# Moving the softmax row maxima into the queries: four wide transposes and four transfers per unit in place of sixteen narrow transposes and two copies

## The chip, the cores and the metric

The kernel runs on one core of a Trainium2 chip. The metric is the device time in microseconds of one execution of the whole program; lower is better. PE is TensorE (matmuls and transposes), PEld its weight loads, DVE is VectorE, ACT is ScalarE, POOL is GpSimd and SP is SyncE, which here only issues transfers.

## The reference

One transformer block on 2048 tokens of width 256: causal attention with 16 query heads and 4 key heads of size 16, then a feed-forward part with 16 experts, of which each token uses two, and a shared expert. The change touches the attention alone.

```python
Q = (x @ Wq.T).reshape(B, T, N_Q_HEAD, HEAD_SIZE).transpose(0, 2, 1, 3)
K = (x @ Wk.T).reshape(B, T, N_KV_HEADS, HEAD_SIZE).transpose(0, 2, 1, 3)
...
Qg = Q.reshape(B, N_KV_HEADS, GROUP, T, HEAD_SIZE)
scores = jnp.einsum('bkgtd,bksd->bkgts', Qg, K) * scale
scores = jnp.where(causal, scores, jnp.finfo(scores.dtype).min)
attn = jax.nn.softmax(scores, axis=-1)
out = jnp.einsum('bkgts,bksd->bkgtd', attn, V)
```

## The kernel before

The queries are cut into four chunks c of 512 tokens, and the four heads that share a key head g are worked on together. A pair (c, g) is a **unit** u; there are 16, in the order of chunks 0, 2, 3, 1 (`UNITS`). A unit has one **step** per block of 128 keys that the causal mask leaves: 4 for each unit of chunk 0 (steps 0 to 15), 12 for chunk 2 (16 to 63), 16 for chunk 3 (64 to 127), 8 for chunk 1 (128 to 159). The last four steps of a unit are on the diagonal and cover 512, 384, 256 and 128 queries.

A step computes scores with the keys on the partitions and the queries along the row: two pairs of matmuls (`score`, line 1353), one exponential on ACT for each pair (line 739) straight out of PSUM, and the products with the values (`values`, line 1369). The softmax maximum is subtracted inside the score matmul. Queries and keys are stored as 96 rows of bf16 parts, and three more rows follow: in the queries `Qs` they hold minus the row maximum, split into three bf16 parts (rows 96 to 98, `KROW` to `SROW`), in the keys they are ones.

So a unit's maxima must be known, and stand in `Qs`, before its first score. They are made by a second pass over the same products:

- `max`, called a maximum below: PE multiplies 128 queries of one head with up to 512 keys (line 1326), and DVE reduces the result to one number per query (line 1037, or line 1041 on the diagonal, followed by a short read of an accumulator). A unit has 16 rows of queries, so 16, 48, 64 or 32 of them.
- `split`: when a unit's last maximum is there, DVE takes the maximum over the key blocks (line 1049), and five small POOL operations split it into three bf16 parts, in `M3` (named `M` in the trace).
- `shift`, in two halves: PE transposes eight 128 x 3 pieces of `M3` into a PSUM bank (line 1334), and DVE copies the 3 x 1024 numbers into rows 96 to 98 of two heads of `Qs` (line 1056). The first score of the unit waits until the second half is copied.

`max`, `shift`, and the transposes and projections of finished units (`turn`, `turn_out`, `project`, `turn_x`, `logits`) share three PSUM banks in turn (`BANK`). PE writes the next one only when DVE has released what stood in that bank, counted by `ring_used`.

The order of all this is one list, `ORDER`, made by `engine_order()` (line 74), and each engine's program walks it. Steps have a length of 1, and less on the diagonal. The maxima of a unit are spread so that its last one is due `AHEAD` lengths before the unit's first step; a `shift` follows its `split` by `TO_SHIFT`, the second half by `APART` more. The first units' maxima are done while the queries are still being transposed (`stack`). The score of a step is issued one step ahead:

```python
    for m, (u, j) in enumerate(STEPS):
        take_later(start[m], ("shift", STEPS[m + 1][0]) if more and STEPS[m + 1][1] == 0 else ())
        if more:
            order.append(("score", m + 1, 0))
        take_maxima(start[m], q, u)
        if m:
            order.append(("values", m - 1, 0))
```

SP's queue loads the inputs at the start, then waits for the last score and loads the experts' weights.

Of the kernel before, what the change touches and what calls it, by code (L numbers as in the profile page):

```python
# [7 lines left out]
BF16 = mybir.dt.bfloat16  # L8
I32 = mybir.dt.int32
U32 = mybir.dt.uint32  # L10
ALU = mybir.AluOpType
# [3 lines left out]
P = 128  # L15
# [15 lines left out]
SCALE = D ** -0.5  # L31
PSLOT = 3
DEEP = 5
RBANKS = 3
# [39 lines left out]
def engine_order():  # L74
# [19 lines left out]

    AHEAD = 3.0
    TO_SHIFT, APART = 1.0, 0.7
    TO_TURN, TO_PROJECT, TO_NORM, BETWEEN = 2.0, 3.5, 7.5, 1.5
# [16 lines left out]
    def take_piece(now):  # L114
        nonlocal taken
        order.append(("max", taken))
        taken += 1
        u = PIECES[taken - 1][0]
        if taken == PIECES_TO[u]:
            order.append(("split", u))  # L120
            later.append((now + TO_SHIFT, ("shift", u, 0)))
            later.append((now + TO_SHIFT + APART, ("shift", u, 1)))

# [113 lines left out]
def program(nc, x, wqkv, wp, rope, wgate, wgu, wdn, wsgu, wsdn, out):  # L237
    with ExitStack() as ctx:
        def sb(name, shape, dt=F32):
            return ctx.enter_context(nc.sbuf_tensor(name, shape, dt))  # L240
# [61 lines left out]
        identb = sb("identb", [P, P], BF16)  # L302
        maskq = sb("maskq", [P, 2 * CW - P])
        unread = sb("unread", [P, 2, CW])
# [3 lines left out]
        nd2 = sb("nd2", [P, DEEP, GH, CT])  # L308
        M3 = sb("M3", [P, DEEP, GH, CT, 4], BF16)
        OT = sb("OT", [P, CW])  # L310
        rden = sb("rden", [P, CT, GH])
        attn = sb("attn", [P, CT, C])
# [99 lines left out]
        neg_step = sem("neg_step")  # L412
        m3_ready = sem("m3_ready")
        s_ready = sem("s_ready")
        exp_done = sem("exp_done")
# [52 lines left out]
        def _(sp):  # L468
# [8 lines left out]
            sp.dma_start(wsdn_sb[:, 0:SH - 1, :], wsdn[0:(SH - 1) * P, :].rearrange("(k p) n -> p k n", p=P)).then_inc(ffn_w, 16)  # L477
            sp.dma_start(wsdn_sb[0:SREST, SH - 1, :], wsdn[(SH - 1) * P:, :]).then_inc(ffn_w, 16)
            sp.wait_ge(s_ready, 2 * len(STEPS))
            sp.dma_start(wgu_sb, wgu).then_inc(expert_w, 16)  # L480
# [23 lines left out]
        def _(pool):  # L504
# [38 lines left out]
            for e in ORDER:  # L543
# [8 lines left out]
                elif e[0] == "split":  # L552

                    u, b = e[1], e[1] % DEEP
                    pool.wait_ge(neg_ready, u + 1)
                    if u >= DEEP:
                        pool.wait_ge(ring_ready, 1 + USE["shift", u - DEEP, 1])
                    pool.tensor_copy(M3[:, b, :, :, 0], neg[:, b]).then_inc(neg_step, 1)  # L558
                    pool.wait_ge(neg_step, 4 * u + 1)
                    pool.tensor_tensor(nd1[:, b], neg[:, b], M3[:, b, :, :, 0], ALU.subtract).then_inc(neg_step, 1)  # L560
                    pool.wait_ge(neg_step, 4 * u + 2)
                    pool.tensor_copy(M3[:, b, :, :, 1], nd1[:, b]).then_inc(neg_step, 1)
                    pool.wait_ge(neg_step, 4 * u + 3)
                    pool.tensor_tensor(nd2[:, b], nd1[:, b], M3[:, b, :, :, 1], ALU.subtract).then_inc(neg_step, 1)
                    pool.wait_ge(neg_step, 4 * u + 4)
                    pool.tensor_copy(M3[:, b, :, :, 2], nd2[:, b]).then_inc(m3_ready, 1)
                    splits += 1
                elif e[0] == "values" and e[2] == 0 and e[1] in DIAG:

                    m = e[1]  # L570
                    u, j = STEPS[m]
                    lo = P * (j - CT * UNITS[u][0])
                    pool.wait_ge(exp_done, 2 * m + 2)
                    pr = probs[:, m % PSLOT, :, lo:lo + P]
                    pool.affine_select(out=pr, in_=pr, compare_op=ALU.is_ge, fill=0.0, base=0,  # L575
                                       pattern=[[0, GH], [1, P]], channel_multiplier=-1).then_inc(masked, 1)
# [180 lines left out]
        def _(dve):  # L757
# [249 lines left out]
            for e in ORDER:  # L1007
# [43 lines left out]
                elif e[0] == "shift":  # L1051

                    _, u, h = e
                    c, g = UNITS[u]
                    h0 = GH * g + 2 * h
                    dve.tensor_copy(Qs[KROW:SROW, h0:h0 + 2, CW * c:CW * c + CW],
                                    bank[KROW:SROW, :].bitcast(BF16).rearrange("p (h t) -> p h t", h=2)
                                    ).then_inc(ring_used, 1)
                elif e[0] == "turn":
# [118 lines left out]
        def _(pe):  # L1178
# [127 lines left out]
            for e in ORDER:  # L1306
# [21 lines left out]
                elif e[0] == "shift":  # L1328
                    _, u, h = e
                    pe.wait_ge(m3_ready, u + 1)  # L1330
                    rows = bank[KROW:SROW, :].bitcast(BF16)
                    for q in range(2):
                        for r in range(CT):
                            t = pe.transpose(rows[:, (CT * q + r) * P:(CT * q + r + 1) * P],  # L1334
                                             M3[:, u % DEEP, 2 * h + q, r, 0:MROW], identb[:, :])
                    t.then_inc(ring_ready, 1)
                elif e[0] == "score":
# [10 lines left out]
                    if j == 0 and h == 0:  # L1348
                        pe.wait_ge(ring_used, USE["shift", u, 1] + 1)
                    if m:  # L1350
# [173 lines left out]
```

## Time and profile before

| | us |
|---|---|
| median of 3 timed executions (806.67 to 809.01) | 808.63 |
| span of the profiled execution, first to last instruction | 807.3 |
| preparation, up to the first score | 0 to 106 |
| attention, first to last score | 106 to 592 |
| feed-forward | 592 to 807 |

The profile gives no time of its own for the profiled execution beside its span, which lies 1.3 us under the median and inside the timed executions' spread. A busy PE in these tables includes the ends of pipelined matmuls, so successive matmuls overlap in the record.

### The profile page before, as it was taken

To read this page: it belongs to the slowest core of one execution; us is meant where nothing else is said; L and a number is where in the kernel's file an instruction comes from. 1 tells how busy PE (TensorE), PEld (TensorE's weight loads), DVE (VectorE), ACT (ScalarE), POOL (GpSimd) and SP (SyncE) were. 2 spreads that over 40 slices of the span, in tenths; PEclk is the share of its full clock that TensorE was granted. 3 is DMA by queue.
4 is the path that set the end of the run, shared out by engine and by line. 5 is a ranking of instruction groups with operands and counts; after the bars stand their busy time and mean duration, and the time that the engine had idled before them with its cause. 6 is when DMAs were issued, how large, how long until landed. Compare 5 with 4: busy or idle time off the path is not lost.

```text
span 807.3 us, 15286 instructions
## 1 busy us (share of the span) xinstructions
PE 743.0 (92%) x5437; PEld 377.4 (47%) x5438; DVE 585.6 (73%) x1566; ACT 428.3 (53%) x638; POOL 161.1 (20%) x262
## 2 busy tenths in 40 slices
PE   5587789999999999999999999999999999999993
PEld 4365533343343333433333333343457667777772
DVE  7877889888989898898888877777315844444427
ACT  1678755455756666577566666657653312222220
POOL 4000131201010101010010100111110047777730
PEclk8887899999999999999999999999999999999996
DMA  5000000000000000000000000000067013333327
GB/s 201 1 1 1 1 1 1 1 2 1 1 27 2 2 1 2 1 1 1 28 1 1 2 1 1 2 1 1 28 276 164 18 54 99 102 104 104 98 91 273
DMA packets 14626, 34.26 MB, mean 42 GB/s; under 512 B 2283, under 2 KB 8907, under 8 KB 14347
## 3 DMA queue, kind: packets, MB, share of 16 engines
q1 hardware_dynamic: 7939, 18.99, 7.1%
q0 software_dynamic: 4512, 12.33, 5.0%
q10 hardware_dynamic: 2112, 2.10, 0.8%
q8 instruction: 40, 0.66, 0.3%
q14 instruction: 23, 0.19, 0.1%
HBM read 23.05 MB, written 10.35 MB: 41 GB/s over the span
## 4 chain that ended last, share of the span: by engine, by line
PE 78%; DVE 11%; ACT 4%; issue 4%; DMA 1%; POOL 1%; SPq 0%; DVEq 0%; POOLq 0%; ACTq 0%
PE ps L1369 18%; PE ps L1326 16%; PE ps L1353 13%; PE ps L1446 7%; PE ps L1479 5%; PE ps L1254 3%; PE ps L1198 2%; PE ps L1302 2%; PE ps L1292 2%; PE ps L1334 2%; PE ps L1394 2%; PE ps L1217 2%; DVE part L1037 2%; DVE unread L1041 2%; PE ps L1432 1%
## 5 line engine op out<-in xcount | busy, mean ns | idle before, releaser
L739 ACT ACTIVATE probs<-ps 128x1024 f32<-128x1024 f32 (+3 forms) x320 | 282.6, 897 | 181.2 <-PE ps L1353 180.4
L1037 DVE TENSOR_REDUCE part<-ps 128x1 f32<-128x512 f32 x384 | 256.1, 688 | 42.3 <-PE ps L1326 38.6
L1326 PE MATMUL ps<-big 96*128 96x512 bf16 (+3 forms) x640 | 215.0, 359 | 13.0 <-DVE part L1041 6.3
L1369 PE MATMUL ps<-probs,V 128*32 128x256 f32 (+1 forms) x2304 | 178.2, 381 | 3.0 <-ACT OT L715 2.2
L1353 PE MATMUL ps<-big 99*128 99x512 bf16 (+3 forms) x640 | 170.6, 349 | 3.4 <-POOL probs L575 2.9
L1041 DVE CUSTOM_DVE_ANT_0 unread<-ps,maskq 128x128 f32<-128x128 f32 (+3 forms) x256 | 121.0, 486 | 16.5 <-PE ps L1326 12.8
L1326 PEld LDWEIGHTS ps<-big 96*128 96x128 bf16 x640 | 60.0, 97 | 154.8 <-DVE part L1037 56.2
L1369 PEld LDWEIGHTS ps<-probs,V 128*32 128x32 f32 x2304 | 45.8, 108 | 102.3 <-issue 84.9
L1353 PEld LDWEIGHTS ps<-big 99*128 99x128 bf16 x640 | 57.5, 99 | 50.0 <-issue 9.7
L558 POOL CAST M<-neg 128x16 bf16<-128x16 f32 x16 | 3.5, 220 | 365.8 <-DVE neg L1049 365.8
L575 POOL TENSOR_SCALAR_AFFINE_SELECT probs<-probs 128x512 f32<-128x512 f32 x64 | 40.5, 635 | 152.4 <-ACT probs L739 152.3
L1446 PE MATMUL ps<-big,probs 128*128 x188 | 63.3, 459 | 0.0
L588 POOL DMA_INDIRECT probs<-xd,tok_i x47 | 45.6, 971 | 75.3 <-DVE tok_i L957 56.0
L687 ACT ACTIVATE probs<-ps 128x176 f32<-128x176 f32 (+1 forms) x63 | 22.4, 355 | 65.3 <-PE ps L1446 38.8
L597 POOL DMA_INDIRECT ys<-probs,row_i x47 | 46.4, 987 | 21.4 <-DVE probs L1151 10.8
L1000 DVE COPY probs<-ps 128x256 f32<-128x256 f32 x47 | 19.9, 424 | 39.7 <-PE ps L1432 39.7
L1479 PE MATMUL ps<-big,probs 88*128 x188 | 48.4, 379 | 0.0
L698 ACT ACTIVATE probs<-ps 88x256 f32<-88x256 f32 x47 | 17.9, 380 | 46.4 <-PE ps L1292 45.4
L1254 PE MATMUL ps<-wsgu_sb,early 128*128 128x352 f32 x128 | 40.7, 461 | 0.0
L1151 DVE COPY probs<-ps 128x256 f32<-128x256 f32 x47 | 20.0, 425 | 27.3 <-PE ps L1479 27.3
L646 ACT ACTIVATE big<-ps 96x1024 bf16<-96x1024 bf16 x30 | 29.8, 1015 | 16.5 <-PE ps L1217 16.4
L1446 PEld LDWEIGHTS ps<-big,probs 128*128 128x128 f32 x188 | 31.9, 190 | 10.0
(164 smaller groups left out, 746.7 us busy)
## 6 DMA issues: line engine op xcount, KB each, us to landing
big<-wgu SPq DMA_DIRECT2D x1, 5632.0 KB
xn<-ys SPq DMA_DIRECT2D x16, 256.0 KB, 4.8
big<-wdn SPq DMA_DIRECT2D x1, 2816.0 KB
x_sb<-x SPq DMA_DIRECT2D x4, 512.0 KB, 6.4
xd<-xn ACTq DMA_DIRECT2D x4, 512.0 KB, 3.2
out<-x_sb SPq DMA_DIRECT2D x8, 256.0 KB, 3.3
probs<-xd,tok_i POOLq DMA_INDIRECT x47
ys<-probs,row_i POOLq DMA_INDIRECT x47, 2.4
```

The source lines that it names most:

```text
L575: pool.affine_select(out=pr, in_=pr, compare_op=ALU.is_ge, fill=0.0, base=0, pattern=[[0, GH], [1, P]], channel_multiplier=-1).then_inc(ma ...
L588: pool.indirect_dma_start(xg[:, t % RING, :], None, xd, bass.IndirectOffsetOnAxis(ap=tok_i[:, t:t + 1], axis=0)).then_inc(xg_in[t % RING], 16)
L597: pool.indirect_dma_start(ys, bass.IndirectOffsetOnAxis(ap=row_i[:, s:s + 1], axis=0), yb[:, s % RING, :], None).then_inc(y_out[s % RING], 16)
L739: act.activation(probs[:, m % PSLOT, 2 * h:2 * h + 2, lo:CW], ps[:, SCB + 2 * h:SCB + 2 * h + 2, lo:CW], ACT.Exp, scale=SCALE).then_inc(ex ...
L1037: dve.tensor_reduce(part[:, u % DEEP, hh, r, k:k + 1], src, AX.X, ALU.max).then_inc(ring_used, 1)
L1041: dve.tensor_tensor_reduce(unread[:, n % 2, 0:w], src, maskq[:, CW - w:CW], 1.0, 3 * NEG, ALU.add, ALU.max, part[:, u % DEEP, hh, r, k:k + ...
L1254: m = pe.matmul(ps[:, (GB, UB)[half] + n % 2, 0:SI], xT_all[:, i, k, :], wsgu_sb[:, k, half * SI:(half + 1) * SI], start=(k == 0), stop=(k ...
L1326: pe.matmul(bank[:, 0:w], Qs[0:KROW, GH * g + hh, t:t + P], Ks[0:KROW, g, CW * k:CW * k + w], start=True, stop=True).then_inc(ring_ready, 1)
L1353: s = pe.matmul(ps[:, SCB + 2 * h + q, lo:CW], Ks[0:SROW, g, P * j:P * j + P], Qs[0:SROW, GH * g + 2 * h + q, CW * c + lo:CW * (c + 1)], s ...
L1369: o = pe.matmul(ps[VC * hh:VC * hh + VC, OB, lo:hi], V[:, j, g, :], probs[:, m % PSLOT, hh, lo:hi], start=(j == 0 and h == 0), stop=(j == ...
L1446: m = pe.matmul(ps[:, GB + b, 0:2 * I], xgT[:, b, k * P:(k + 1) * P], wgu_sb[:, bass.ds(e, 1), k, :], start=(k == 0), stop=(k == KC - 1))
L1479: m = pe.matmul(ps[:, DB, 0:C], hT[0:IH, q % 2, k * P:(k + 1) * P], wdn_sb[:, bass.ds(e, 1), k, :], start=(k == 0), stop=(k == 1))
```

## The change

`shift` is one event per unit. `M3` keeps the 12 numbers of a query (four heads, three parts) side by side, so that one transpose of 128 x 12 serves four heads, and four transposes serve a unit. DVE copies the 12 x 512 result once into a buffer `shift_rows` in SBUF (two of them, in turn), waits for that copy, and releases the bank. SP then moves three rows at a time to the four heads of `Qs`, by four transfers of 3 KB each. The first score of the unit waits for the four transfers instead of for DVE. `AHEAD` goes from 3 to 4. A mask table is narrower.

```diff
-    AHEAD = 3.0
-    TO_SHIFT, APART = 1.0, 0.7
+    AHEAD = 4.0
+    TO_SHIFT = 1.0
...
-            later.append((now + TO_SHIFT, ("shift", u, 0)))
-            later.append((now + TO_SHIFT + APART, ("shift", u, 1)))
+            later.append((now + TO_SHIFT, ("shift", u)))
...
-        M3 = sb("M3", [P, DEEP, GH, CT, 4], BF16)
+        M3 = sb("M3", [P, DEEP, CT, GH * MROW], BF16)
...
+        shift_rows = sb("shift_rows", [GH * MROW, SHIFTS, CW], BF16)
...
+            for e in ORDER:
+                if e[0] == "shift":
+
+                    u = e[1]
+                    c, g = UNITS[u]
+                    sp.wait_ge(shift_copied, u + 1)
+                    for hh in range(GH):
+                        sp.dma_start(Qs[KROW:SROW, GH * g + hh, CW * c:CW * c + CW],
+                                     shift_rows[MROW * hh:MROW * hh + MROW, u % SHIFTS, :]).then_inc(shift_in[u % SHIFTS], 16)
             sp.wait_ge(s_ready, 2 * len(STEPS))
...
-                    _, u, h = e
-                    c, g = UNITS[u]
-                    h0 = GH * g + 2 * h
-                    dve.tensor_copy(Qs[KROW:SROW, h0:h0 + 2, CW * c:CW * c + CW],
-                                    bank[KROW:SROW, :].bitcast(BF16).rearrange("p (h t) -> p h t", h=2)
-                                    ).then_inc(ring_used, 1)
+                    u = e[1]
+                    if u >= SHIFTS:
+                        dve.wait_ge(shift_in[u % SHIFTS], 16 * GH * (u // SHIFTS))
+                    dve.tensor_copy(shift_rows[:, u % SHIFTS, :], bank[0:GH * MROW, 0:CW // 2].bitcast(BF16)
+                                    ).then_inc(shift_copied, 1)
+                    dve.wait_ge(shift_copied, u + 1)
+                    dve.nop().then_inc(ring_used, 1)
...
-                    rows = bank[KROW:SROW, :].bitcast(BF16)
-                    for q in range(2):
-                        for r in range(CT):
-                            t = pe.transpose(rows[:, (CT * q + r) * P:(CT * q + r + 1) * P],
-                                             M3[:, u % DEEP, 2 * h + q, r, 0:MROW], identb[:, :])
+                    rows = bank[0:GH * MROW, 0:CW // 2].bitcast(BF16)
+                    for r in range(CT):
+                        t = pe.transpose(rows[:, r * P:(r + 1) * P], M3[:, u % DEEP, r, :], identb[:, :])
                     t.then_inc(ring_ready, 1)
...
                     if j == 0 and h == 0:
-                        pe.wait_ge(ring_used, USE["shift", u, 1] + 1)
+                        pe.wait_ge(shift_in[u % SHIFTS], 16 * GH * (u // SHIFTS + 1))
```

The new `AHEAD` also moves the maxima. Three places show how; line numbers of the changed kernel are 12 to 14 higher (maxima 1326 became 1340 on PE, scores 1353 became 1365, values 1369 became 1381, the transposes 1334 became 1347; on DVE 1037 and 1041 became 1050 and 1054, the copy 1056 became 1069, the statistics 1093 became 1107).

On PE, the first steps after the first score, before the change. Rows with `128x128` to `128x512` from `big` alone on lines 1326 and 1340 are maxima, those on lines 1353 and 1365 scores:

```order
L1353 MATMUL ps<-big 128x512 x4
L1334 MATMUL ps<-identb,M 3x128 x16
L1353 MATMUL ps<-big 128x384 x2
L1326 MATMUL ps<-big 128x128
L1326 MATMUL ps<-big 128x256 x4
L1326 MATMUL ps<-big 128x384
L1353 MATMUL ps<-big 128x384 x2
L1326 MATMUL ps<-big 128x384 x3
L1326 MATMUL ps<-big 128x512 x2
L1353 MATMUL ps<-big 128x256 x2
L1326 MATMUL ps<-big 128x512
L1369 MATMUL ps<-probs,V 32x256 x4
```

And the same place with the change:

```order
L1347 MATMUL ps<-identb,M 12x128 x4
L1365 MATMUL ps<-big 128x384 x2
L1340 MATMUL ps<-big 128x128
L1340 MATMUL ps<-big 128x256 x4
L1340 MATMUL ps<-big 128x384 x2
L1365 MATMUL ps<-big 128x384 x2
L1340 MATMUL ps<-big 128x384 x2
L1340 MATMUL ps<-big 128x512 x3
L1365 MATMUL ps<-big 128x256 x2
L1340 MATMUL ps<-big 128x512 x2
```

Between the same two scores there are now more maxima. Counted through the list from the first score on, 53 maxima stood ahead of the first score of step 10 and 61 do now; ahead of step 16, the first of chunk 2, 76 and now 81.

On DVE, around the `shift` of unit 5, in chunk 2, before the change (the statistics are those of the layer norm of the finished chunk):

```order
L1037 TENSOR_REDUCE part<-ps 128x1 x2
L1056 COPY big<-ps 3x2x512
L1093 BN_STATS stats<-x_sb 128x6 x4
L1096 BN_AGGR mv<-stats 128x2 x4
L1098 TENSOR_SCALAR var<-mv 128x4
L1056 COPY big<-ps 3x2x512
L1041 ISA unread,part<-ps,maskq 128x128
```

And now:

```order
L1069 COPY shift_rows<-ps 12x512
L1050 TENSOR_REDUCE part<-ps 128x1
L1054 ISA unread,part<-ps,maskq 128x128
L1054 ISA part 128x1
L1050 TENSOR_REDUCE part<-ps 128x1 x2
L1054 ISA unread,part<-ps,maskq 128x128
L1054 ISA part 128x1
L1050 TENSOR_REDUCE part<-ps 128x1
L1107 BN_STATS stats<-x_sb 128x6 x4
L1110 BN_AGGR mv<-stats 128x2 x4
L1112 TENSOR_SCALAR var<-mv 128x4
```

The one copy now comes some maxima ahead of the statistics, where the second of two copies came behind them.

On PE, the end of unit 14 and the `shift` of the last unit, 15, before the change (`identf,xn` are transposes for the feed-forward part):

```order
L1353 MATMUL ps<-big 128x384 x2
L1369 MATMUL ps<-probs,V 32x256 x4
L1353 MATMUL ps<-big 128x384 x2
L1369 MATMUL ps<-probs,V 32x256 x4
L1334 MATMUL ps<-identb,M 3x128 x16
L1403 MATMUL ps<-identf,xn 128x128 x4
L1353 MATMUL ps<-big 128x256 x2
```

And now:

```order
L1347 MATMUL ps<-identb,M 12x128 x4
L1365 MATMUL ps<-big 128x384 x2
L1381 MATMUL ps<-probs,V 32x256 x4
L1365 MATMUL ps<-big 128x384 x2
L1381 MATMUL ps<-probs,V 32x256 x4
L1415 MATMUL ps<-identf,xn 128x128 x4
L1365 MATMUL ps<-big 128x256 x2
```

The transposes stand one step earlier, ahead of the two pairs of 384 columns. The same holds for units 8 to 11: their `shift` stood ahead of the first score of step 62, 78, 94 and 110 and stands ahead of that of step 61, 77, 93 and 109, where the unit begins with step 64, 80, 96 and 112.

## Rows read from the trace of the kernel before

**Rows 1.** The page: span, and busy time by engine.

```profile
span 807.3 us, 15286 instructions
PE 743.0 (92%) x5437; PEld 377.4 (47%) x5438; DVE 585.6 (73%) x1566; ACT 428.3 (53%) x638; POOL 161.1 (20%) x262
```

**Rows 2.** Windows: length, busy us of PE, PEld, DVE, ACT, POOL; clock, DMA share.

```profile
84.00:140.00 56.00, 48.57 (x399) 24.83 (x398) 50.62 (x172) 33.06 (x45) 12.24 (x31) 0.93 0.01 1
140.00:575.00 435.00, 424.98 (x3565) 160.49 (x3563) 361.03 (x875) 274.34 (x319) 44.67 (x111) 1.00 0.01 4
```

**Rows 3.** Chain that ended last, by line, of 140:576, then of 84:140.

```profile
by line: PE ps L1369 30.4%; PE ps L1326 26.9%; PE ps L1353 22.9%; PE ps L1334 2.6%; PE ps L1394 2.4%; DVE part L1037 2.4%; issue 2.1%; ACT probs L739 1.4%; DVE unread L1041 1.3%; PE ps L1378 1.2%; PE ps L1411 0.8%; PE ps L1403 0.7%; DVE sta
...
by line: PE ps L1326 18.3%; DVE unread L1041 12.7%; issue 11.6%; PE ps L1369 9.5%; DVE big L1056 7.1%; PE ps L1353 6.4%; PE ps L1334 5.7%; DVE part L1037 5.6%; PE ps L1217 5.5%; ACT big L638 3.7%; ACT big L646 3.5%; DVE part L1041 2.5%; ACT
```

**Rows 4.** Groups by line: busy us, mean ns, then idle before and releaser.

```profile
L1334 PE MATMUL ps<-identb,M 128*3 128x128 bf16 x256 | 18.6, 221 | 0.7 <-POOL M L566 0.5 <-DVE part L1037 0.2
L1056 DVE COPY big<-ps 3x1024 bf16<-3x1024 bf16 x32 | 21.6, 694 | 5.9 <-PE ps L1334 5.2
L1037 DVE TENSOR_REDUCE part<-ps 128x1 f32<-128x512 f32 x384 | 256.1, 688 | 42.3 <-PE ps L1326 38.6
```

**Rows 5.** Timeline of PE around unit 8: start, us, operation.

```profile
303.31 0.49 PE L1353 MATMUL ps<-big 99*128 99x384 bf16 x2
...
305.80 0.39 PE L1326 MATMUL ps<-big 96*128 96x512 bf16 x1
306.11 1.05 PE L1334 MATMUL ps<-identb,M 128*3 128x128 bf16 x16
...
307.33 0.60 PE L1326 MATMUL ps<-big 96*128 96x512 bf16 x2
...
311.62 1.03 PE L1353 MATMUL ps<-big 99*128 99x512 bf16 x4
```

**Rows 6.** Timeline of PE around the shift of unit 15.

```profile
567.17 0.50 PE L1353 MATMUL ps<-big 99*128 99x384 bf16 x2
...
569.08 1.06 PE L1334 MATMUL ps<-identb,M 128*3 128x128 bf16 x16
...
573.69 1.04 PE L1353 MATMUL ps<-big 99*128 99x512 bf16 x4
```

**Rows 7.** Timeline around the shift of unit 5; idle and releaser in brackets.

```profile
191.15 0.70 DVE L1056 COPY big<-ps 3x1024 bf16<-3x1024 bf16 x1
191.88 1.41 DVE L1093 BATCH_NORM_STATS2 stats<-x_sb 128x6 f32<-128x256 f32 x4
193.80 0.70 DVE L1056 COPY big<-ps 3x1024 bf16<-3x1024 bf16 x1
194.55 0.62 PE L1326 MATMUL ps<-big 96*128 96x512 bf16 x2 [1.66 <-DVE big L1056]
```

**Rows 8.** Groups by line and shape: other copies and reductions of DVE.

```profile
L1000 DVE COPY probs<-ps 128x256 f32<-128x256 f32 x47 | 19.9, 424 | 39.7 <-PE ps L1432 39.7
L840 DVE COPY big<-ps 96x1024 bf16<-96x1024 bf16 x10 | 6.8, 685 | 8.9 <-PE ps L1217 8.8
L1110 DVE COPY early<-ps 128x512 f32<-128x512 f32 x8 | 5.5, 688 | 4.9 <-PE ps L1403 4.8
```

**Rows 9.** Timeline: a DVE write, a wait for it (line 1086), the next operation.

```profile
186.85 0.69 DVE L1084 TENSOR_TENSOR x_sb<-ps,x_sb 128x512 f32<-128x512 f32 x1 [0.87 <-PE ps L1394]
187.80 0.29 DVE L1041 CUSTOM_DVE_ANT_0 unread<-ps,maskq 128x128 f32<-128x128 f32 x1 [0.26 <-DVEq L1087]
```

**Rows 10.** SP's queue: start, us, issues.

```profile
2.31 1.53 SPq L470 DMA_DIRECT2D x_sb<-x  x3
```

**Rows 11.** Transfers: KB each, median us to landing (the first in 797:807 alone).

```profile
out<-x_sb SPq DMA_DIRECT2D x5, 256.0 KB, 2.1
xn<-ys SPq DMA_DIRECT2D x16, 256.0 KB, 4.8
wgate_sb<-wgate SPq DMA_DIRECT2D x1, 16.0 KB, 7.5
```

More of the change, by code:

```diff
@@ L32 @@
 PSLOT = 3
+SHIFTS = 2
 DEEP = 5
@@ L302, in program @@
         identb = sb("identb", [P, P], BF16)
-        maskq = sb("maskq", [P, 2 * CW - P])
+        maskq = sb("maskq", [P, CW])
         unread = sb("unread", [P, 2, CW])
@@ L413, in program @@
         m3_ready = sem("m3_ready")
+        shift_copied = sem("shift_copied")
+        shift_in = [sem(f"shift_in{b}") for b in range(SHIFTS)]
         s_ready = sem("s_ready")
@@ L554, in _ @@
                     u, b = e[1], e[1] % DEEP
+                    m3 = M3[:, b, :, :].rearrange("p r (h m) -> p h r m", m=MROW)
                     pool.wait_ge(neg_ready, u + 1)
                     if u >= DEEP:
-                        pool.wait_ge(ring_ready, 1 + USE["shift", u - DEEP, 1])
-                    pool.tensor_copy(M3[:, b, :, :, 0], neg[:, b]).then_inc(neg_step, 1)
+                        pool.wait_ge(ring_ready, 1 + USE["shift", u - DEEP])
+                    pool.tensor_copy(m3[:, :, :, 0], neg[:, b]).then_inc(neg_step, 1)
                     pool.wait_ge(neg_step, 4 * u + 1)
-                    pool.tensor_tensor(nd1[:, b], neg[:, b], M3[:, b, :, :, 0], ALU.subtract).then_inc(neg_step, 1)
+                    pool.tensor_tensor(nd1[:, b], neg[:, b], m3[:, :, :, 0], ALU.subtract).then_inc(neg_step, 1)
                     pool.wait_ge(neg_step, 4 * u + 2)
-                    pool.tensor_copy(M3[:, b, :, :, 1], nd1[:, b]).then_inc(neg_step, 1)
+                    pool.tensor_copy(m3[:, :, :, 1], nd1[:, b]).then_inc(neg_step, 1)
                     pool.wait_ge(neg_step, 4 * u + 3)
-                    pool.tensor_tensor(nd2[:, b], nd1[:, b], M3[:, b, :, :, 1], ALU.subtract).then_inc(neg_step, 1)
+                    pool.tensor_tensor(nd2[:, b], nd1[:, b], m3[:, :, :, 1], ALU.subtract).then_inc(neg_step, 1)
                     pool.wait_ge(neg_step, 4 * u + 4)
-                    pool.tensor_copy(M3[:, b, :, :, 2], nd2[:, b]).then_inc(m3_ready, 1)
+                    pool.tensor_copy(m3[:, :, :, 2], nd2[:, b]).then_inc(m3_ready, 1)
                     splits += 1
@@ L1328, in _ @@
                 elif e[0] == "shift":
-                    _, u, h = e
+                    u = e[1]
                     pe.wait_ge(m3_ready, u + 1)
-                    rows = bank[KROW:SROW, :].bitcast(BF16)
-                    for q in range(2):
-                        for r in range(CT):
-                            t = pe.transpose(rows[:, (CT * q + r) * P:(CT * q + r + 1) * P],
-                                             M3[:, u % DEEP, 2 * h + q, r, 0:MROW], identb[:, :])
+                    rows = bank[0:GH * MROW, 0:CW // 2].bitcast(BF16)
+                    for r in range(CT):
+                        t = pe.transpose(rows[:, r * P:(r + 1) * P], M3[:, u % DEEP, r, :], identb[:, :])
                     t.then_inc(ring_ready, 1)
```

## The prediction

> **What bounds the kernel now.** I read the page first: PE is busy 92% of the span, DVE 73% [rows 1]. Such shares mix stages, so I cut the attention in two by the windows. From 140 to 575 us PE is busy 424.98 of 435 us, DVE 361.03 [rows 2], and the chain that ended last is made of PE's scores, maxima and values: 80% in three lines, with DVE's reductions at 2.4 and 1.3% [rows 3]. There PE is the bound, and PE time that goes away is time that goes away. From 84 to 140 us it is different: DVE is busy 50.62 of 56 us, PE 48.57 [rows 2], and the chain hops between them, with DVE's copy of the maxima at 7.1% and the transposes at 5.7% [rows 3]. There a DVE microsecond counts at least as much as one of PE.
>
> **Transposes removed.** 16 per unit become 4: 192 of 256 go. What one costs is not its mean of 221 ns [rows 4], which holds the pipeline's end: 16 of them in a row take 1.05 or 1.06 us [rows 5, 6], and that less one end of 0.22, over 15, is 56 ns. The new ones stream the same 128 columns, from 12 columns of weights where it was 3; I take the same 56 ns. For units 5 to 15, where PE decides, that is 11 x 12 x 56 ns = **7.4 us**. From above, the group's busy time gives 18.6/256 = 73 ns each [rows 4], which would make 9.6 us of the same 132.
>
> The trace disagrees here with the Trainium skill ("TensorE: Matmul & The Clock Gate", section "Back-to-back issue gap"), which gives about 81 ns for each pair of weight load and matmul of 128 columns in a sustained stream. By that, these 132 would be worth 10.7 us. The sum goes by the 56 ns of the row.
>
> **DVE's copies.** Two of 694 ns [rows 4] become one of 12 x 512 bf16. A copy of 128 x 256 f32 from PSUM takes 424 ns and one of 512 takes 688 [rows 8], so 264 ns for 256 columns and some 160 fixed. The copy of 96 x 1024 bf16 takes 685 [rows 8], as much as 512 of f32; half of it should take what 256 of f32 take, 0.43 us. Behind it DVE waits for its own write; the same construction after the projection left it idle for 0.26 us [rows 9]. So 0.69 us replaces 1.39: 0.70 us less per unit, 11 us of DVE in all. Late in the attention that is worth little, since PE decides, except at unit 5: the second copy came behind 1.4 us of statistics, and PE stood 1.66 us for its bank [rows 7]. The statistics stay, but the copy is no longer behind them. Between nothing and 1.7 I take **1.2 us**.
>
> **Maxima earlier.** The number of maxima is the same; 8 more of them now stand ahead of step 10, whose scores began at about 142 us, and 5 more ahead of step 16. A full one holds DVE for 688 ns [rows 4]; mixed with diagonal ones I take 0.65, so 5.2 us more of DVE work by 142 us. Against it stand four units' copies, 4 x 0.70 = 2.8, and their transposes. If DVE decided all along, this stretch would grow by 2.4 us. If its chain shares decide, 7.1 and 5.7% of 56 us are 7.2 us of which new shifts would leave about 4 x (0.39 + 0.69) = 4.3: a gain of 2.9. What grows is given back later: by step 16 three of the eight are evened out, and from there PE has 5 maxima fewer to do, at 0.21 us each (two of 512 columns take 0.60 us, one alone 0.39 [rows 5]), which is 1.1 us. Between -2.4 and +4, nearer the middle, I take **+0.4 us** for everything up to step 16, with what it leaves behind.
>
> **The transfers.** The first score of a unit now hangs on a longer path: transposes 0.39 us (three of 56 ns and the end), DVE's queue, copy 0.43, SP's four issues, the landing of the last. Three issues took 1.53 us [rows 10], so the fourth starts 1.5 us after the first. Landings: 2.1 us for transfers alone, 4.8 in a crowd, 7.5 for 16 KB behind 2 MB [rows 11]. During the attention the engines for transfers are busy 1% [rows 2], so I take 2.1. For the signal from DVE to SP I put 0.1 (PE started 0.05 after the end of the copy that it waited for [rows 7]). Without a queue on DVE this is 0.39 + 0.43 + 0.1 + 1.5 + 2.1 = 4.5 us, with two reductions ahead 5.9.
>
> Is that covered? For unit 8 the new place is ahead of the score at 303.31, and the unit began at 311.62 [rows 5]: 8.3 us, less about 0.9 of old transposes in between and 0.2 of new ones added: 7.6. Units 9 to 11 have the same pattern. Unit 15 is the tightest: 573.69 - 567.17 [rows 6] = 6.5, less 0.9, plus 0.2: 5.8, but DVE has no maxima left there, so 4.5 stands against it. The other units have longer. All covered: **0 us**. If a landing took 4.8 with the queue, 8.6 would miss 7.6 by 1.0 four times and 7.2 miss 5.8 by 1.4: 5.4 us lost. SP's queue holds nothing else that is due; the experts' weights behind these transfers wait for the last score, as before. POOL's split writes the same 16 numbers per operation, at another stride; the mask table is built in the preparation, off the chain. Both are put at nothing.
>
> The Trainium skill speaks against this part ("DMA: Bandwidth & Descriptors", section "Rules for kernel authors"): transfers under 64 KB are mostly overhead and should be put together. No transfer this small lies in this trace, and 2.1 us is its row at 256 KB; what the rule would cost here is the third rival below.
>
> **Sum.** 7.4 + 1.2 + 0.4 - 0 = 9.0 us. The profiled execution's span of 807.3 becomes 798.3; the median of the runs stood 1.3 us above that span, so the time should be **799.6 us**.
>
> **Rivals.**
> - *More than that:* the transposes are worth the 73 ns of their busy time, all 192, which is 14.0, and the early stretch gains rather than loses. About 794.5 us. For it speaks that units 0 to 4 lie on a chain in which both of their operations stand; against it that the maxima there grow.
> - *The early maxima eat it:* DVE becomes the bound up to step 10 and is not released, and later more of the units run at DVE's pace, since in 84:140 it already has only 5 us of slack [rows 2]. Then 2.4 us are lost early, and 8 maxima, crowded in ahead of each later unit's start, cost DVE waits as at unit 5, some 0.5 us each for 11 units. 808 us, no change. Against it: after 140 us DVE has 74 us of slack.
> - *Scores wait for transfers, and it is slower than before:* the place is the first score of units 8 to 11 and 15, the price is the path less the cover. With 4.8 us landings it is 805. It decides once the five waits take back 9 us, about 1.8 us each; the path must then be about 9.4 us, a landing near 5.6 with the queue on DVE. At the 7.5 us of the slowest small row, the path is 11.3 and 9.9, the waits 4 x 3.7 + 4.1 = 19, and the time 818 us. Against it: that row stood behind 2 MB of other transfers, and nothing is under way here.
> - *It does not do what it says:* the transposes with 12 columns of weights cost more than those with 3. Even at twice the 56 ns, 64 of them would cost only 3.6 us more. 803 us; I count it with the late transfers.
>
> **How the numbers follow.** The forecast has 0.62, for 796 to 803; more than that 0.10; partly late transfers or dearer transposes, 803 to 806, 0.13; no change 0.09; slower 0.06. Runs of this kernel can tell 0.3%, 2.4 us, from no change, so faster means under 806.2: 0.62 + 0.10 + 0.13 = 0.85; within it 0.09; slower 0.06. The range of 794 to 805.5 leaves out the last two and a small end on each side.
>
> **What would show it.** The profile after should have 64 transposes in place of 256 with about 56 ns from start to start; 16 copies of about 0.43 us, each followed by an idle 0.26; four issues on SP in about 2 us and landings near 2.1; no idle time of PE ahead of scores that a transfer ended. PE from step 16 to the last score should be busy as before and end some 8.5 us sooner relative to step 16, and step 16 should start within 3 us of its old time. The prediction is wrong if PE shows gaps at the first scores of units 8 to 11 and 15, if maxima wait for DVE in more places after 140 us, or if the early stretch grows by more than 3 us.

## The result, and the profile after

The changed kernel takes **813.87 us** (median of 4 runs, 812.88 to 814.83) against 808.58 for the kernel before, timed beside it (806.67 to 809.01): a ratio of 1.0076, with a 95% interval of 1.0059 to 1.0093. It is slower, by 0.8%. The forecast was 799.6, with a range that ended at 805.5.

The engines did what the change asks of them. The page after, against [rows 1]:

```profile
span 810.5 us, 14964 instructions
PE 741.3 (91%) x5245; PEld 369.9 (46%) x5246; DVE 569.4 (70%) x1550; ACT 427.3 (53%) x638; POOL 162.7 (20%) x262
```

The new shift itself, as groups by line, in the order of [rows 4]:

```profile
L1347 PE MATMUL ps<-identb,M 128*12 128x128 bf16 x64 | 7.0, 240 | 0.7 <-POOL M L579 0.6
L1069 DVE COPY shift_rows<-ps 12x512 bf16<-12x512 bf16 x16 | 6.5, 405 | 4.4 <-PE ps L1347 4.2 <-DVE x_sb L1098 0.2
```

And once on the timeline, for unit 9:

```profile
357.22 0.39 PE L1347 MATMUL ps<-identb,M 128*12 128x128 bf16 x4
...
357.93 0.40 DVE L1069 COPY shift_rows<-ps 12x512 bf16<-12x512 bf16 x1
...
358.36 2.69 SPq L489 DMA_DIRECT2D big<-shift_rows  x4
358.59 0.29 DVE L1054 CUSTOM_DVE_ANT_0 unread<-ps,maskq 128x128 f32<-128x128 f32 x1 [0.25 <-DVEq L1072]
```

There are 64 transposes where there were 256, four in 0.39 us; 16 copies of 0.405 us (the prediction said 0.43); an idle 0.25 us behind each (0.26). So the time was not lost in the shift. Where it went, the stretches of [rows 2] begin to tell (length; busy PE, PEld, DVE, ACT, POOL; granted clock; share and rate of transfers):

```profile
84.00:140.00 56.00, 47.17 (x339) 21.59 (x337) 47.60 (x170) 30.85 (x42) 11.65 (x29) 0.84 0.01 2
140.00:575.00 435.00, 420.07 (x3388) 153.80 (x3387) 347.80 (x859) 272.73 (x316) 45.97 (x110) 0.97 0.01 4
```

From 140 to 575 us PE is busy for less time than before and at a clock of 0.97, and DVE and ACT are not busier than before either. So something else holds PE up. The list of waits (engine and line that waited, what it waited for; us in all, times, the longest) has it in its first row:

```profile
PE ps L1381 <- POOL probs L588: 8.9, 3, 3.1
```

Line 1381 is `values`; line 588 is the **mask**: on a diagonal step POOL sets to zero what lies above the diagonal in `probs`, before PE multiplies it with the values. The kernel before had such waits, smaller, in a row that the prediction didn't read:

```profile
PE ps L1353 <- POOL probs L575: 2.9, 2, 1.6
```

POOL walks the same list as the other engines, and it has two kinds of work in the attention: masks, and the five operations of a unit's `split`, which wait for the unit's last maximum. With `AHEAD` at 4 a split stands earlier in that list. Before, POOL's list ran: mask of step 9, split of unit 4, mask of 10; and mask of 125, split of unit 13, mask of 126. Now it runs: split 3, mask 0; mask 7, split 4, mask 8; split 13, mask 124. The timeline at the third place:

```profile
498.77 0.69 DVE L1054 CUSTOM_DVE_ANT_0 unread<-ps,maskq 128x512 f32<-128x512 f32 x1
499.39 0.08 DVE L1054 DVE_READ_ACCUMULATOR2_ANT part<- 128x1 f32 x1
499.50 0.18 DVE L1062 TENSOR_REDUCE neg<-part 128x16 f32<-128x32 f32 x1
499.75 0.25 POOL L571 CAST M<-neg 128x16 bf16<-128x16 f32 x1 [23.19 <-DVE neg L1062]
500.08 0.23 POOL L573 TENSOR_TENSOR nd<-neg,M 128x16 f32<-128x16 f32 x1
500.37 0.25 POOL L575 CAST M<-nd 128x16 bf16<-128x16 f32 x1
500.70 0.23 POOL L577 TENSOR_TENSOR nd<-nd,M 128x16 f32<-128x16 f32 x1
500.99 0.25 POOL L579 CAST M<-nd 128x16 bf16<-128x16 f32 x1
501.14 1.22 POOL L588 TENSOR_SCALAR_AFFINE_SELECT probs<-probs 128x512 f32<-128x512 f32 x2
...
501.83 1.08 PE L1381 MATMUL ps<-probs,V 128*32 128x256 f32 x8 [2.88 <-POOL probs L588]
```

Read it upwards from the last row. PE stood 2.88 us for a mask. The mask started at 501.14, when POOL's split ended; the split started at 499.75, when DVE had reduced the unit's last maximum. POOL had been idle for 23.19 us, and spent the end of them waiting for that reduction with a mask behind it that was due. The same happens at 114.6 us (2.92 us) and at 146.9 (3.14).

The idle time is not all. The windows around the third wait show the clock falling behind it; in the kernel before all four have 1.00:

```profile
495.00:500.00 5.00, 3.95 (x35) 1.20 (x34) 3.80 (x10) 3.24 (x4) 0.25 (x1) 1.00 0.00 0
500.00:505.00 5.00, 3.17 (x21) 0.91 (x21) 0.90 (x3) 0.60 (x1) 2.50 (x7) 0.59 0.00 0
505.00:510.00 5.00, 5.00 (x31) 1.75 (x32) 2.05 (x6) 0.92 (x3) 0.84 (x2) 0.50 0.01 2
510.00:515.00 5.00, 4.43 (x34) 1.46 (x36) 3.12 (x11) 4.51 (x6) 0.00 (x0) 0.89 0.00 0
```

0.50 is the lower level, 1.2 GHz. PE works at it for some 10 us after the wait, busy nearly throughout.

### The profile page after: what moved, and what is told of

It reads as the page before. It is cut to its first block, busy times and chain, and to the rows that moved or that the text cites. A ratio compares the mean times of both kernels' runs of the same rounds, so it can differ in the third digit from the quotient of the medians.

```text
span 810.5 us, 14964 instructions
## 1 busy us (share of the span) xinstructions
PE 741.3 (91%) x5245; PEld 369.9 (46%) x5246; DVE 569.4 (70%) x1550; ACT 427.3 (53%) x638; POOL 162.7 (20%) x262
## 4 chain that ended last, share of the span: by engine, by line
PE 76%; DVE 10%; ACT 6%; issue 5%; DMA 1%; POOL 1%; SPq 0%; DVEq 0%; POOLq 0%; ACTq 0%
PE ps L1381 18%; PE ps L1340 16%; PE ps L1365 13%; PE ps L1458 7%; PE ps L1491 5%; PE ps L1268 3%; PE ps L1212 2%; ACT probs L752 2%; PE ps L1316 2%; PE ps L1306 2%; DVE part L1050 2%; PE ps L1406 2%; PE ps L1231 2%; PE ps L1444 1%; DVE unread L1054 1%
## 5 line engine op out<-in xcount | busy, mean ns | idle before, releaser
L1340 PE MATMUL ps<-big 96*128 96x512 bf16 (+3 forms) x640 | 217.5, 365 | 12.0 <-DVE part L1054 5.4
L1381 PE MATMUL ps<-probs,V 128*32 128x256 f32 (+1 forms) x2304 | 181.6, 388 | 12.6 <-POOL probs L588 8.9
L1365 PE MATMUL ps<-big 99*128 99x512 bf16 (+3 forms) x640 | 173.0, 355 | 1.6 <-ACT probs L752 1.4
```

The lines of the kernel that those rows point to most:

```text
L1340: pe.matmul(bank[:, 0:w], Qs[0:KROW, GH * g + hh, t:t + P], Ks[0:KROW, g, CW * k:CW * k + w], start=True, stop=True).then_inc(ring_ready, 1)
L1365: s = pe.matmul(ps[:, SCB + 2 * h + q, lo:CW], Ks[0:SROW, g, P * j:P * j + P], Qs[0:SROW, GH * g + 2 * h + q, CW * c + lo:CW * (c + 1)], s ...
L1381: o = pe.matmul(ps[VC * hh:VC * hh + VC, OB, lo:hi], V[:, j, g, :], probs[:, m % PSLOT, hh, lo:hi], start=(j == 0 and h == 0), stop=(j == ...
```

## The experiments

**How they are compared.** Beside the medians I use PE's timeline: the start of the first score of a step. What lies ahead of step 0 differs by chance (the same kernel, profiled twice, started step 0 at 102.06 and at 104.53 us), but from step 0 on the two agree within 0.05 us in each stretch. The table has the us between the starts of two steps; the last column is the whole from step 0 to step 159.

| kernel | median us | steps 0-10 | 10-28 | 28-112 | 112-159 | 0-159 |
|---|---|---|---|---|---|---|
| before | 808.58 | 33.89 | 61.76 | 258.47 | 130.90 | 485.02 |
| changed | 813.87 | 40.13 | 62.48 | 253.44 | 135.61 | 491.66 |
| order only | 824.35 | 41.58 | 65.78 | 257.96 | 134.46 | 499.78 |
| shift only | 803.94 | 32.67 | 59.03 | 255.45 | 133.17 | 480.32 |
| changed, split behind | 795.49 | 36.92 | 55.94 | 253.44 | 127.68 | 473.98 |
| the same again | 796.20 | 36.97 | 55.93 | 253.44 | 127.67 | 474.01 |
| before, split behind | 804.22 | 33.69 | 60.45 | 258.47 | 129.35 | 481.96 |
| order only, split behind | 812.13 | 41.03 | 59.45 | 257.94 | 131.94 | 490.36 |
| shift only, split behind | 798.93 | 34.39 | 59.01 | 255.46 | 127.29 | 476.15 |
| split behind, moved twice | 799.62 | 36.94 | 57.45 | 254.87 | 129.13 | 478.39 |
| split behind but for unit 13 | 798.81 | 36.96 | 55.94 | 253.43 | 131.63 | 477.96 |
| split behind, 3 then 4 ahead | 798.63 | 34.41 | 59.52 | 254.83 | 129.14 | 477.90 |
| order only, split behind, 3 then 4 | 809.06 | 33.80 | 59.69 | 259.30 | 130.43 | 483.22 |

The medians come from four groups of runs, each with the kernel before in it: at 808.58 us beside the changed kernel, at 807.87, 808.14 and 809.41 beside the others. A ratio is always to the kernel before of the same group. The stretches come from one profiled execution of each kernel.

**Order only and shift only.** The first takes the kernel before and changes one number; the second takes the changed kernel and sets the number back:

```diff
-    AHEAD = 3.0
+    AHEAD = 4.0
```

> The kernel before with maxima four steps ahead and nothing else (old transposes, old copies). Mask theory: the loss comes from POOL, where the split of units 3, 4 and 13 now stands ahead of a diagonal step's mask, so that PE waits about 3 us for values at three places and then runs at 1.2 GHz for a while; all of that is here too, without the 8 us that the new shift gains: 818 to 824 us, with three PE waits of 2.5 to 3.5 us ended by the mask. Crowding theory (DVE can't keep up with maxima that come earlier): also slower, 815 to 824, but with the loss spread over many short waits for reductions. Shift theory (the transfers or the wait behind the copy cost the time): as before, within 0.3% of 808.6.

> The changed kernel with maxima three steps ahead, as before. Mask theory: no wait of 3 us for a mask; the shift gains 8 us, but the cover of the transfers at units 8 to 11 is 4.1 us and at unit 15 3.1 us, against a path of about 5.5 us (four issues at 0.68 us), so first scores wait 1 to 2.5 us five times: 803 to 809. Crowding theory: 800 to 809. Shift theory: 812 or more, slower than before even with the old order.

Order only took 824.35 us, a ratio of 1.0195 (1.0165 to 1.0224), with PE waiting 8.7 us for masks in three places; the time lies just above the 818 to 824 that were expected. Shift only took 803.94, a ratio of 0.9946 (0.9928 to 0.9963); its list of waits:

```profile
PE ps L1365 <- POOL probs L588: 3.0, 2, 1.7
PE ps L1365 <- DMA big<-shift_rows: 1.5, 3, 0.7
```

So the loss comes with the moved maxima, in either shift, and the new shift gains. With the maxima three ahead, first scores do wait for transfers, a little. That is what four ahead covers: in the changed kernel no row of waits names a transfer. The profiled execution of shift only also holds a stretch at 0.50 (500 to 505 us) behind a mask wait of 1.68 us; its steps 112 to 159 take 5.9 us more than with the split behind (133.17 against 127.29).

**The split behind.** Both orders stay; only POOL takes a unit's split three maxima later than the list has it, or at the unit's shift if that comes first. The same was done to the kernel before.

```diff
+def pool_order(late):
+    out, held = [], []
+    for e in ORDER:
+        if e[0] == "shift":
+            out += [x for x, n in held if x[1] == e[1]]
+            held = [(x, n) for x, n in held if x[1] != e[1]]
+        if e[0] == "split":
+            held.append((e, late))
+        else:
+            out.append(e)
+        if e[0] == "max":
+            held = [(x, n - 1) for x, n in held]
+            out += [x for x, n in held if n == 0]
+            held = [(x, n) for x, n in held if n]
+    return out
...
+POOL_ORDER = pool_order(3)
...
-            for e in ORDER:
+            for e in POOL_ORDER:
```

> The changed kernel; only POOL's own order differs: a unit's split is taken three maxima later, or at its shift if that comes first, so that the mask that stood behind it goes ahead. Mask theory: the three PE waits of 2.9 to 3.1 us for a mask and the stretches of half clock behind them go: 796 to 802 us, faster than before. Crowding theory: PE's waits for reductions stay, 811 to 815. Shift theory: 811 to 815.

> The kernel before with POOL's split taken three maxima later, old shift, maxima three steps ahead. Mask theory: before has the same wait at two places in a smaller form (PE waits 1.3 and 1.6 us for a mask at units 4 and 13): 803 to 807 us. Crowding and shift theory: 808.6, no difference.

The changed kernel so edited took 795.49 us (793.33 to 796.68), a ratio of 0.9856 (0.9839 to 0.9872), 0.5 us better than the range expected; the kernel before so edited 804.22, a ratio of 0.9956 (0.9942 to 0.9970). No PE wait for a mask of any size is left in either (0.4 us is the most). Unit 13 in the first of them, on the timeline (its lines are 20 higher):

```profile
489.24 0.25 POOL L591 CAST M<-neg 128x16 bf16<-128x16 f32 x1 [3.01 <-DVE neg L1082]
...
490.50 0.25 POOL L599 CAST M<-nd 128x16 bf16<-128x16 f32 x1
490.65 1.23 POOL L608 TENSOR_SCALAR_AFFINE_SELECT probs<-probs 128x512 f32<-128x512 f32 x2
490.90 0.38 PE L1367 MATMUL ps<-identb,M 128*12 128x128 bf16 x4 [0.40 <-POOL M L599]
```

POOL has done a mask, waits 3.01 us instead of 23.19, and now PE's transposes wait 0.40 us for the split. That is the price of the edit: 1.7 us in three places. The windows, for comparison with those of the changed kernel above:

```profile
84.00:140.00 56.00, 49.53 (x357) 22.10 (x356) 50.91 (x177) 31.65 (x43) 12.35 (x30) 0.88 0.01 2
140.00:575.00 435.00, 424.62 (x3535) 157.08 (x3527) 346.84 (x869) 284.43 (x330) 47.85 (x113) 1.00 0.02 5
```

In the same 435 us PE is as busy as before the change [rows 2], and gets more done. Between this kernel and the changed one stand the three stalls: 40.13 - 36.92 = 3.2 us, 62.48 - 55.94 = 6.5 and 135.61 - 127.68 = 7.9, together 17.7 for 8.9 us of idle time. From step 28 to step 112, where both take splits and masks in the same order, they agree to 0.01 us. The second stall can be read from one window over the steps 10 to 28 of each kernel, the changed one first:

```profile
142.95:205.44 62.49, 57.58 (x447) 23.30 (x446) 48.62 (x123) 32.55 (x41) 9.49 (x22) 0.92 0.01 1
138.99:194.92 55.93, 53.51 (x447) 22.21 (x446) 48.44 (x123) 32.57 (x41) 8.90 (x21) 1.00 0.01 2
```

The matmuls are the same 447. PE is idle 2.5 us longer (62.49 - 57.58 against 55.93 - 53.51), and the same matmuls keep it busy 4.1 us longer, at a clock of 0.92.

Not all of the 7.9 us is the third stall's. Behind step 128 lie 2.5 of them: the low clock behind the stall lasts beyond that step, and near 542 us the clock dips once more (0.69 from 540 to 545), behind an idle 1.15 us of PE that both kernels have. The next experiment shows that dip by itself, at 1.5 us, and a kernel without any wait for a mask has it too (three ahead early, below: 0.57 from 528 to 532). So some 16 of the 17.7 us belong to the stalls.

**One stall by itself.** As the kernel with the split behind, but unit 13's split left where the changed kernel has it:

```diff
-            held.append((e, late))
+            (out if e[1] == 13 else held).append(e if e[1] == 13 else (e, late))
```

> The changed kernel with POOL's splits three maxima later, except that of unit 13, which stands ahead of the mask of step 124 as in the changed kernel. Mask theory: one PE wait of about 3 us at step 124 with a granted clock of about 0.5 in the 10 us behind it, and about 5 us in all (what the changed kernel lost between the steps 112 and 128 against the one with every split behind): 799.5 to 802. If only the idle time counts and the low clock behind it costs nothing: 798 to 799. If splits ahead of masks are not what costs: 795.5.

798.81 us (798.4 to 802.1), a ratio of 0.9880 (0.9837 to 0.9923). The wait is back, and the windows around it:

```profile
PE ps L1401 <- POOL probs L608: 2.9, 1, 2.9
```

```profile
485.00:490.00 5.00, 4.04 (x36) 1.20 (x34) 3.90 (x10) 3.25 (x4) 0.16 (x1) 1.00 0.00 0
490.00:495.00 5.00, 3.06 (x37) 1.30 (x38) 1.79 (x5) 0.95 (x2) 2.82 (x8) 1.00 0.00 0
495.00:500.00 5.00, 5.00 (x45) 1.87 (x43) 3.16 (x12) 3.81 (x6) 0.64 (x1) 1.00 0.01 2
```

The same wait, 2.89 us where it was 2.88, and this time the clock stays at 1.00. From step 112 to step 128 this kernel needs 47.00 us against 44.49 with every split behind: the stall alone costs 2.5. In the changed kernel, with the low clock behind it, the same stretch took 49.90: 5.4. So the low clock was worth 2.9 us there, and the length of PE's wait alone does not decide whether it comes. I had expected it to come; the measured time is that of the case in which only idle time counts. What is left of the 3.95 us by step 159 lies behind step 128, where the clock dips once at 528 us (0.58 from 528 to 532) behind an idle 1.15 us of PE; the kernel with every split behind has the same idle time and no dip.

**The other two corners.** The split behind, with the old shift at four ahead and with the new shift at three:

> The kernel before (16 transposes, two copies) with the maxima four steps ahead, and POOL takes a unit's split three maxima later in its order. Mask theory (the maxima four ahead cost time only because splits then stand ahead of masks on POOL): no PE wait for masks, and the time of the same kernel with the maxima three ahead and the split behind, 804.2, within 2 us: 802 to 806, some 19 us under the 824.4 of the same kernel without that edit. Crowding theory (more maxima ahead of each step make DVE the bound early): 812 or more, with the steps 10 to 16 starting 4 us or more after those of before.

> The changed kernel with the maxima three ahead instead of four and POOL's split three maxima later. Mask theory: no wait for masks; the new shift takes off what it takes off at four ahead, less what the first scores of units 8 to 11 and 15 wait for their transfers, whose cover is one step's maxima shorter (0.4 us of slack where it was 2.8; the split now comes later, so it can turn into waits of 0 to 1 us each): 796 to 801. If the four steps are themselves a burden to DVE, this one is faster than the 795.5 with four ahead: under 794.

Order only with the split behind took 812.13 us, a ratio of 1.0044 (1.0020 to 1.0068). This missed: no mask is waited for, 12 us of the 824.35 are gone, and it is still 8 us above the kernel before with the split behind. The table says where: steps 0 to 10 take 41.03 us instead of 33.69. The windows over these steps, three ahead first:

```profile
106.37:140.05 33.68, 30.52 (x226) 11.85 (x226) 30.20 (x89) 16.00 (x23) 9.88 (x21) 0.95 0.01 1
104.85:145.87 41.02, 37.19 (x234) 13.51 (x234) 35.56 (x100) 16.36 (x23) 9.63 (x20) 0.83 0.00 1
```

With the old shift the early maxima do cost time. That they do it by crowding DVE, as the rival had it, isn't shown: of the 7.3 us PE is busy 6.7 and idle only 0.7, DVE's share of the stretch falls from 90 to 87%, and the clock falls from 0.95 to 0.83. The clock alone isn't it either: the new shift at three ahead has 0.80 in these steps and takes 34.39. What costs the 7.3 us stays open. The new shift with the split behind took 798.93 at three ahead (794.3 to 800.48; ratio 0.9856, 0.9806 to 0.9906) and 795.49 at four: there the four steps are no burden. Steps 0 to 10 are 2.5 us longer (36.92 against 34.39), and 10 to 28 are 3.1 shorter. Some 1.5 of these 3.1 is a dip of the clock at three ahead (0.73 from 190 to 195 us); another 2.0 come back between 28 and 112, where at three ahead first scores wait for transfers again.

**Three ahead early, four later.** To see whether the early part is lost or only moved, `AHEAD` was 3 for the units 0 to 4 and 4 for the others, in both shifts, beside the kernel with the split behind once more:

```diff
-        left = [(done_to[PIECES_TO[v]] - done_to[taken]) / max(first[v] - AHEAD - now, 1e-3)
+        left = [(done_to[PIECES_TO[v]] - done_to[taken]) / max(first[v] - (AHEAD if v > 4 else 3.0) - now, 1e-3)
```

> The changed kernel with POOL's split three maxima later, and the maxima three steps ahead for the units 0 to 4, four for the later ones: the maxima up to step 12 stand as at three, from step 16 on nearly as at four. Four ahead made the steps 0 to 10 2.5 us longer there (36.9 against 34.4 us). If that is lost time, this one takes about 793, 791 to 794, the same kernel with four throughout about 795.5. If it is only work done sooner and given back by step 28, both take the same: within 1.5 us of one another.

> The kernel before (16 transposes, two copies) with POOL's split three maxima later, and the maxima three steps ahead for the units 0 to 4, four for the later ones. With four throughout it took 812.1, with three 804.2, and 7 us of the difference stood between the steps 0 and 10. Early crowding: that loss goes, 803 to 807. If four ahead costs it anywhere, or the 812.1 came of something else than the early maxima: 809 to 813.

> The changed kernel with POOL's split three maxima later, once more, beside the other two on the same chip. Mask theory: 793 to 797.5 as the first time, no wait of PE for a mask, and a ratio to the kernel before whose interval holds 0.986.

With the new shift 798.63 us (795.29 to 804.05; ratio 0.9881, 0.9826 to 0.9937), against 796.20 for four throughout (795.2 to 796.89; ratio 0.9841, 0.9813 to 0.9869): no gain, so the early maxima were not lost time. The 2.5 us saved up to step 10 come back as 3.6 between 10 and 28, some of it in a dip of the clock (0.77 from 188 to 192 us) that the other kernel hasn't, and 1.4 more between 28 and 112. Where it should have been within 1.5 us it is 2.4 above, in medians whose runs overlap. On PE's timeline it is 3.9 longer, and two dips of the clock, this one and the one at 528 us, are some 3 of that, at the 1.5 that such a dip costs by itself (unit 13's stall above, the doubled transfers below). With the old shift, 809.06, a ratio of 0.9998 (0.9980 to 1.0015): the early 7 us are gone (33.80 from step 0 to 10), yet the time lies at the edge of the other case (809 to 813), 3 us under four throughout and 5 above three. From step 0 to 159 it needs only 1.3 us more than at three (483.22 against 481.96); the rest lies outside the attention, where the program is the same, and stays open.

**The transfers doubled.** With the split behind, each unit's rows are also sent to rows of `shift_rows` that nothing reads, ahead of the four transfers that count, and DVE and PE wait for all eight:

```diff
-        shift_rows = sb("shift_rows", [GH * MROW, SHIFTS, CW], BF16)
+        shift_rows = sb("shift_rows", [2 * GH * MROW, SHIFTS, CW], BF16)
...
                     for hh in range(GH):
+                        sp.dma_start(shift_rows[MROW * (GH + hh):MROW * (GH + hh) + MROW, u % SHIFTS, :],
+                                     shift_rows[MROW * hh:MROW * hh + MROW, u % SHIFTS, :]).then_inc(shift_in[u % SHIFTS], 16)
+                    for hh in range(GH):
...
-                        pe.wait_ge(shift_in[u % SHIFTS], 16 * GH * (u // SHIFTS + 1))
+                        pe.wait_ge(shift_in[u % SHIFTS], 32 * GH * (u // SHIFTS + 1))
```

> The changed kernel with POOL's split three maxima later, and each unit's rows moved twice: four more transfers of the same size to rows that nothing reads, issued ahead of the four that count, and the first score waits for all eight. Four issues took 2.6 to 2.7 us on SP, so the path is that much longer. Transfers merely covered: of 2.7 to 3.0 us of slack at units 8 to 11 nearly nothing is left but no wait, and unit 15 (1.6) waits about 1 us: 0 to +2 us against 795.5, 795 to 798. If the small transfers cost time by themselves (on the engines for transfers, or by their writes beside PE's reads), twice of them shows at every unit: 799 or more.

799.62 us (796.69 to 800.38), a ratio of 0.9867 (0.9826 to 0.9909): 4 us more, by the median as much as was expected if the transfers themselves cost time. The waits say otherwise:

```profile
564.87 1.04 PE L1388 MATMUL ps<-big 99*128 99x512 bf16 x4 [1.38 <-DMA big<-shift_rows]
```

That is unit 15, the tightest. From step 0 to 159 this kernel is 4.4 us longer. 1.4 of it is this wait. Another 1.4 lies between steps 28 and 112, at the starts of the units 8 to 11, by 0.3 to 0.5 each: the 2.7 us used up their cover. The last 1.5 lies between 10 and 28, where the granted clock dips to 0.67 from 190 to 195 us behind an idle 1.35 us; the kernel that it is compared with has the same idle time, and 1.00. Units 6 and 7, which have more cover, show nothing (28 to 60: 96.46 in both). So doubling used up the cover, and the transfers cost nothing beyond it that I could see.

## Why the prediction was wrong

**The step that failed is "Maxima earlier".** It priced DVE's work and the chain of PE and DVE, between -2.4 and +4 us, and took +0.4 for everything up to step 16. It asked what the moved maxima do to the two engines that make them, and not what the `split` that hangs on them is queued ahead of. POOL's list was named only for the stride of its writes and put at nothing. In the changed kernel the steps 0 to 16 take 61.94 us instead of 52.32, 9.6 more, which is one of the signs of being wrong that the text named. Unit 13's stall, far behind that stretch, costs 5.4 between the steps 112 and 128. With the split behind the masks in both kernels the steps 0 to 16 take 52.18 against 50.67: 1.5 us lost, where the text had 0.4 gained, and inside its bounds. So the term held for what it priced, but for its sign, and partly by luck: four ahead costs steps 0 to 10 2.5 us with the new shift and 7.3 with the old, where the text had put in 2.4 at most.

**None of the rivals was it.** "The early maxima eat it" has DVE as the bound. The early maxima do cost time with the old shift (order only with the split behind; whether through DVE is open), but with the new shift it is given back later, and it isn't what stops PE in the changed kernel. (The 794.5 of "More than that" is 808.6 less the 14.0 of its transposes alone; with the rest of the sum, as it reads, it would be lower.) A rival with POOL's queue would have been there to find: before the change PE already waited 1.59 and 1.26 us for masks behind the splits of units 13 and 4, and a comparison of POOL's list shows both splits, and unit 3's, one or two masks earlier.

**Transposes removed, 7.4 us: right in size.** Between steps 28 and 112 the changed kernel gains 5.03 us on the kernel before, with six new shifts. Of these 0.53 come with the order alone (258.47 against 257.94, split behind in both), so a shift is worth 4.5/6 = 0.75 us. Put down to the transposes alone, though a copy goes with them, that is 62 ns for each one removed, where I had 56. At three ahead the same difference is 3.0 us (258.47 against 255.46), with waits for transfers in it; the four shifts behind step 112 gave 1.7 (129.35 against 127.68), with the moved maxima in it. Four in a row take 0.39 us; less one end of 0.22 over three, this is 57 ns with 12 columns of weights too. The 81 ns of the Trainium skill ("TensorE: Matmul & The Clock Gate", section "Back-to-back issue gap") would have made, as an estimate, 0.97 us per shift; the trace doesn't bear it out here.

**DVE's copies: right in their length, wrong in the 1.2 us for unit 5.** They take 0.405 and 0.25 us for 0.43 and 0.26. But the bank that PE waited 1.66 us for [rows 7] is only the first to come behind the statistics; now a reduction stands there, and PE waits for that:

```profile
199.97 0.39 PE L1340 MATMUL ps<-big 96*128 96x512 bf16 x1 [1.36 <-DVE part L1050]
```

With the split behind it is 1.35. So 0.3 us was gained, not 1.2.

**The transfers, put at 0: right, with wrong pieces.** Four issues take 2.69 us, so the fourth starts 2.0 after the first, where I had 1.5. The last packet came about 1.4 us after its issue began, where I had 2.1. The two errors nearly cancel: the path to the last packet came to 4.3 to 4.6 us against 4.5. From its last packet to the first score a unit has 2.7 to 3.0 us at units 8 to 11 and 1.6 at unit 15; with the transfers doubled, scores that wait start 0.3 to 0.4 us after the last packet, so that much of it is not to spare. The Trainium skill's rule against small transfers ("DMA: Bandwidth & Descriptors", section "Rules for kernel authors") is true of their price here, 2.69 us of issuing for 12 KB, and costs nothing while SP has nothing else to do and the cover is there; doubling them shows where it ends.

**The sum.** With the split behind in both, the change is worth 481.96 - 473.98 = 8.0 us from step 0 to 159 and 804.22 - 795.49 = 8.7 in the medians, where the prediction had 9.0. That agreement is partly luck. The 8.0 are -1.5 up to step 16, 2.8 from there to step 28, 5.0 to step 112 and 1.7 behind it; and in the 2.8 is a dip of the clock that only the kernel before with the split behind has (0.57 from 195 to 199 us). At the 1.5 that such a dip cost elsewhere, 6.5 are left. The masks that it left out cost some 16 us on PE's timeline.

**What stays open.** Of these 16 us 8.9 are PE's waits. That the low clock makes up the rest was seen at two of the three places: 2.9 us at unit 13, by a kernel with the wait and without the low clock, and 4.1 at unit 4, where the same matmuls took longer (the clock was 0.59, 0.50 and 0.88 from 145 to 160 us). At the first place the clock was at 0.50 ahead of the wait already, from 105 us on, as it was there with the split behind, and the 2.92 us cost 3.2. Why the clock falls after one wait and not after an equal one is not settled, nor what the early maxima cost with the old shift.

## What to carry to other kernels

When a change moves an event in a list that several engines walk, go through every engine that takes part in it, the idle ones above all, and ask what is queued behind its wait: an engine that is busy 20% of the time can stop the one that is the bound. A wait of the bound on such an engine that is already there before the change, however short, is the place to look first. Here a few lines that let POOL take its split behind the due masks turn 0.8% slower into 1.4% faster, so an effect of the order has to be taken out before the shift itself can be judged.

## What the runs showed of the hardware

After a short wait PE may go on at the lower clock, and equal waits are not treated alike. Behind 2.88 us of idle time at 499 us the granted clock was 0.50 for some 10 us, behind 2.89 at 489 us in another kernel it stayed at 1.00. Behind 1.59 us at unit 13 in the kernel before it stayed at 1.00, behind 1.68 at the same place in shift only it was 0.50 from 500 to 505 us. Behind 1.35 us near 190 us it stayed at 1.00 in one kernel and fell to 0.67 (190 to 195 us) in another. On PE's timeline the low clock cost between 1.5 and 4.1 us a time. Issuing a transfer of three rows of 1 KB takes SP 0.67 us, four in a row 2.69, more than the 0.51 of the three in [rows 10].
